# The chain of the last batch of a fused expert and attention kernel: other order, other engines and other buffers for some of its steps

## The diff under test

- The k and v projections come before those of q and the gate. Their four matmuls with the high part of the condition wait for that part alone, and the two with the low part for the low part. k and v have a semaphore of their own.
- In the last chain the outer products are written to the PSUM banks `pg`, free by then, instead of the SBUF tile `kv`, and the scans read them there.
- In the last chain the product of the gate, gamma and the centred values moves from GpSimd, where it stood behind a block of early scores, to VectorE ahead of the Newton steps, and reads the centred values in PSUM. Their copy to SBUF is dropped.
- In the last chain the two diagonal blocks are made on ScalarE.
- GpSimd splits the weights `w1` ahead of the last block of early scores, not behind it.
- The pooling matmul comes ahead of the transposes.
- Fillers: five more before the last down matmuls, two more before the projections, three instead of five before the transposes of the exponentials.

```diff
--- before.py
+++ after.py
...
@@ -559,8 +559,9 @@
                     early_scores(2 * pb - 1)
             mask_of(LAST)
             query_states(LAST, last=True)
+            pool.wait_ge(w1_hi_done, 1)
+            nc.gpsimd.tensor_tensor(w1_lo[:, :], w1_raw[:, :], w1_hi[:, :].bitcast(F32), ALU.subtract).then_inc(w1_lo_done, 1)
             early_scores(2 * LAST - 2)
-            scale_norm(LAST)
...
             scored = 0
-            pool.wait_ge(w1_hi_done, 1)
-            nc.gpsimd.tensor_tensor(w1_lo[:, :], w1_raw[:, :], w1_hi[:, :].bitcast(F32), ALU.subtract).then_inc(w1_lo_done, 1)
...
@@ -719,10 +718,11 @@
                     act.wait_ge(down_done, b * UNITS)
                     nc.scalar.activation(c_hi[:, :], acc[:, 0:T], ACT.Copy).then_inc(cond_hi, 1)
                 if n == 3:
-                    act.wait_ge(kvqg_ready, b)
+                    act.wait_ge(kv_ready, b)
                     nc.scalar.activation(v_hi[:, :], r0[:, T:2 * T], ACT.Copy).then_inc(v_hi_done, 1)
                     nc.scalar.activation(kT[:, :], r0[:, 0:T], ACT.Copy).then_inc(k_done, 1)
                 if n == 4:
+                    act.wait_ge(qg_ready, b)
                     nc.scalar.activation(qT[:, :], r1[:, 0:T], ACT.Copy, scale=HEAD_SCALE).then_inc(q_done, 1)
                     nc.scalar.activation(gT[:, :], r1[:, T:2 * T], ACT.Silu,
                                          bias=col[:, C_BG:C_BG + 1]).then_inc(gate_done, 1)
@@ -735,8 +735,16 @@
                                          scale=col[:, C_BETA:C_BETA + 1]).then_inc(betaT_done, 1)
                 if n == 8:
                     act.wait_ge(cen_ready, b)
-                    nc.scalar.activation(cenT[:, :], r1[:, 0:T], ACT.Copy).then_inc(cen_done, 1)
+                    if not last:
+                        nc.scalar.activation(cenT[:, :], r1[:, 0:T], ACT.Copy).then_inc(cen_done, 1)
                     nc.scalar.activation(sqT[:, :], r1[:, 0:T], ACT.Square).then_inc(sq_done, 1)
+                if n == 9 and last:
+
+                    g = nw[:, 3 * JT:4 * JT]
+                    act.wait_ge(rstd_step, pb * (RSTEPS + JT) + RSTEPS)
+                    for j in range(JT):
+                        nc.scalar.activation(diag[:, j * P:(j + 1) * P], ident[:, :], ACT.Copy,
+                                             scale=g[:, j:j + 1]).then_inc(rstd_step, 1)
                 if n == 10 and last:
...
-            def scan(m):
-                s = (m % 2) * 2 * T
+            def kv_slot(m, last):
+
+                return pg[m % 2][:, :] if last else kv[:, m % 2 * 2 * T:(m % 2 + 1) * 2 * T]
+
+            def scan(m, last):
                 vec.tensor_tensor_scan(state[:, m * 512:m * 512 + 512], const[:, K_DECAY:K_DECAY + 512],
-                                       kv[:, s:s + 512], 0.0, ALU.mult, ALU.add).then_inc(state_done, 1)
-
-            def outer(pb, m):
+                                       kv_slot(m, last), 0.0, ALU.mult, ALU.add).then_inc(state_done, 1)
+
+            def outer(pb, m, last):
 
                 dve.wait_ge(vb_ready, 4 * pb + m + 1)
-                s = (m % 2) * 2 * T
                 src = (r2, r0)[m % 2]
-                vec.tensor_tensor(kv[:, s:s + 512].rearrange("p (a t) -> p a t", a=2),
+                vec.tensor_tensor(kv_slot(m, last).rearrange("p (a t) -> p a t", a=2),
                                   src[:, :].rearrange("p (a t) -> p a t", a=2),
                                   kT[:, :].unsqueeze(1).broadcast_to((P, 2, T)), ALU.mult).then_inc(kv_done, 1)
...
-            def rstd_end(pb):
+            def rstd_end(pb, last):
 
                 h, a, c, g = (nw[:, k * JT:(k + 1) * JT] for k in range(4))
                 st = stepper(rstd_step, pb * (RSTEPS + JT) + 5)
                 for k in range(1, NEWTON):
                     newton(st, h, a, c, g_ret, g if k == NEWTON - 1 else g_ret)
-                for j in range(JT):
-                    vec.tensor_scalar(diag[:, j * P:(j + 1) * P], ident[:, :], g[:, j:j + 1], None,
-                                      ALU.mult).then_inc(rstd_step, 1)
+                if not last:
+                    for j in range(JT):
+                        vec.tensor_scalar(diag[:, j * P:(j + 1) * P], ident[:, :], g[:, j:j + 1], None,
+                                          ALU.mult).then_inc(rstd_step, 1)
...
                 if n == 4:
-                    outer(pb, 0)
-                    outer(pb, 1)
+                    outer(pb, 0, last)
+                    outer(pb, 1, last)
                     dve.wait_ge(kv_done, 4 * pb + 1)
-                    scan(0)
...
                     if not first:
+                        if n == 9 and last:
+
+                            dve.wait_ge(sq_done, b)
+                            dve.wait_ge(gammaT_done, b)
+                            vec.tensor_tensor(gammaT[:, :], gammaT[:, :], r1[:, 0:T], ALU.mult).then_inc(scaled_done, 1)
                         if n == 9:
...
-            def keep_busy(n):
+            def keep_busy(n, into=pu[1]):
 
                 for _ in range(n):
-                    mmul(pu[1][:, :], p_hi[:, 0:P], p_hi[:, :], start=True, stop=True)
+                    mmul(into[:, :], p_hi[:, 0:P], p_hi[:, :], start=True, stop=True)
...
             def chain(n, b, pb, middle=False):
                 if n == 2:
+                    fill(pb, 2)
+                    pe.wait_ge(cond_hi, b)
+                    kv_of = ((WK, r0[:, 0:T]), (WV, r0[:, T:2 * T]))
+                    for k, (at, dst) in enumerate(kv_of):
+                        mmul(dst, p_hi[:, at:at + P], c_hi[:, :], start=(k == 0), stop=False)
+                        mmul(dst, p_lo[:, at:at + P], c_hi[:, :], start=False, stop=False)
                     pe.wait_ge(cond_lo, b)
-                    for i, dst in ((WK // P, r0[:, 0:T]), (WV // P, r0[:, T:2 * T]), (WQ // P, r1[:, 0:T]),
-                                   (WGATE // P, r1[:, T:2 * T])):
+                    for k, (at, dst) in enumerate(kv_of):
+                        last = mmul(dst, p_hi[:, at:at + P], c_lo[:, :], start=False, stop=(k == 1))
+                    last.then_inc(kv_ready, 1)
+                    for i, dst in ((WQ // P, r1[:, 0:T]), (WGATE // P, r1[:, T:2 * T])):
                         last = project(i, dst)
-                    last.then_inc(kvqg_ready, 1)
+                    last.then_inc(qg_ready, 1)
...
                 if n == 12 and not middle:
                     fill(pb, 1)
                     pe.wait_ge(x2_done, b)
+                    mmul(r2[0:A, 0:T], projw[:, WPOOL:WPOOL + A], x2T[:, :], start=True, stop=True).then_inc(pre_ready, 1)
                     for j in range(JT):
                         last = nc.tensor.transpose(r1[:, j * P:(j + 1) * P], x2T[:, j * P:(j + 1) * P], ident[:, :])
                     last.then_inc(x2t_ready, 1)
-                    mmul(r2[0:A, 0:T], projw[:, WPOOL:WPOOL + A], x2T[:, :], start=True, stop=True).then_inc(pre_ready, 1)
...
                 if n == 15:
-                    fill(pb, 5)
+                    fill(pb, 3)
                     pe.wait_ge(exp_done, JT * pb + JT)
                     for j in range(JT):
                         for l in range(JT):
...
+                    if last and n == 0:
+                        pe.wait_ge(h_done, B * UNITS - 1)
+                        keep_busy(5, pu[0])
                     if n < 2 and not first:
                         down((b - 1) * UNITS, b - 1, UNITS - 2 + n)
                     if not first:
```

More of the change, by code:

```diff
@@ L241, in build @@
         hi_done, lo_done, down_done = sem("hi_done"), sem("lo_done"), sem("down_done")
-        cond_hi, cond_lo, kvqg_ready = sem("cond_hi"), sem("cond_lo"), sem("kvqg_ready")
+        cond_hi, cond_lo, kv_ready, qg_ready = sem("cond_hi"), sem("cond_lo"), sem("kv_ready"), sem("qg_ready")
         v_hi_done, v_lo_done, k_done, q_done, gate_done = (
@@ L1044, in chain @@
                 if n == 4:
-                    outer(pb, 0)
-                    outer(pb, 1)
+                    outer(pb, 0, last)
+                    outer(pb, 1, last)
                     dve.wait_ge(kv_done, 4 * pb + 1)
-                    scan(0)
+                    scan(0, last)
                 if n == 5:
                     dve.wait_ge(state_done, 4 * pb + 1)
-                    outer(pb, 2)
+                    outer(pb, 2, last)
                     dve.wait_ge(kv_done, 4 * pb + 2)
-                    scan(1)
+                    scan(1, last)
                 if n == 6:
                     dve.wait_ge(state_done, 4 * pb + 2)
-                    outer(pb, 3)
+                    outer(pb, 3, last)
                     dve.wait_ge(kv_done, 4 * pb + 3)
-                    scan(2)
+                    scan(2, last)
                 if n == 7:
                     dve.wait_ge(kv_done, 4 * pb + 4)
-                    scan(3)
+                    scan(3, last)
                     if last:
@@ L1153, in batch @@
                     if n == 9 and not first:
```

(2 more changed lines are left out.)

## The program it belongs to

```python
x = x + _L0_attn_ref(_L0_cond_ref(x, fside, prob, Wg, Wu, Wd, Sg, Su, Sd), Wq, Wk, Wv, Wg, bg, Wo, bo, ln_gamma, ln_beta)
x = x + _L0_ffn_ref(_L0_cond2_ref(x, W1, b1, v, itok), in_proj_w, in_proj_b, out_w, out_b, ...)

# cond: 8 gated experts and a shared one, all of them for every token
# attn (retention), from the output of cond:
Q, K, V = (split_heads(x @ W) for W in (Wq, Wk, Wv)); G = swish(x @ Wg + bg)
ret = einsum('bhts,bhsd->bhtd', (Q K^T / scale) * gamma_h ** (t - s) * (t >= s), V)
out = ((ret - mu) / sqrt(var + 1e-3) * ln_gamma + ln_beta) * G @ Wo + bo
# cond2: scores = tanh(hidden @ W1 + b1) @ v; a masked softmax over positions pools hidden
# ffn: attention over the 8 sequences at each position, layernorm, one of 8 experts by top-2, layernorm
```

## Baseline

| | |
|---|---|
| median of 3 runs | 617.26 us (616.61 to 618.84) |
| profiled execution | 617.76 us |
| its span | 616.0 us |
| busy, share of the span | PE 91%, PEld 81%, DVE 82%, ACT 46%, POOL 44% |
| chain that ended last, by engine | PE 50%, DVE 31%, issue 11%, POOL 5%, ACT 1% |

### Its profile

How to read it: one execution, slowest core, us unless ns; L and a number is a source line. 1 busy time by engine, 2 the same in 40 slices (tenths; PEclk the granted TensorE clock), 3 DMA queues, 4 the chain that set the end, 5 groups by cost and what they waited for, 6 DMA issues and landing times.

```text
span 616.0 us, 10957 instructions
## 1 busy us (share of the span) xinstructions
PE 559.2 (91%) x3862; PEld 496.0 (81%) x3862; DVE 502.1 (82%) x923; ACT 284.4 (46%) x526; POOL 271.9 (44%) x237
## 2 busy tenths in 40 slices
PE   6886999999999999999999999989877779998993
PEld 5786988989998998999899889979654657666762
DVE  5999888797888878878887888888574998887475
ACT  6673536535553644465365445536312024543441
POOL 3555123031514324271543438172674657849222
PEclk9998999999999999999999999999797997998998
DMA  8830000100100110111012011102470000000001
GB/s 279 290 127 0 2 0 19 43 1 15 40 22 0 34 61 0 32 45 34 0 51 77 0 43 42 51 0 60 149 313 1 0 1 1 1 1 1 1 18 52
DMA packets 17575, 29.33 MB, mean 48 GB/s; under 512 B 1664, under 2 KB 12168, under 8 KB 17552
## 3 DMA queue, kind: packets, MB, share of 16 engines
q1 hardware_dynamic: 17552, 29.04, 13.7%
HBM read 23.40 MB, written 5.64 MB: 47 GB/s over the span
## 4 chain that ended last, share of the span: by engine, by line
PE 50%; DVE 31%; issue 11%; POOL 5%; ACT 1%; DMA 1%; SPq 0%; DVEq 0%; ACTq 0%; POOLq 0%
DVE h_lo L944 5%; DVE state L986 4%; PE pu L295 4%; PE pu L297 4%; PE pu L296 4%; PE pg L295 4%; POOL state L491 4%; PE acc L295 3%; PE pg L297 3%; PE pg L296 3%; PE acc L296 3%; PE acc L297 3%; DVE hidden L959 3%; DVE kv L994 2%; DVE atn L1110 2%
## 5 line engine op out<-in xcount | busy, mean ns | idle before, releaser
L959 DVE SCALAR_TENSOR_TENSOR hidden<-hidden,coef,pu 128x512 f32<-128x512 f32 x144 | 106.0, 739 | 46.1 <-PE pu L297 29.3
L771 ACT ACTIVATE hidden<-pg 128x512 f32<-128x512 f32 x144 | 85.2, 597 | 112.9 <-PE pg L297 102.0
L944 DVE TENSOR_TENSOR h_lo<-hidden,h_hi 128x512 fp32r<-128x512 f32 x144 | 133.3, 927 | 1.5 <-DVE lnT L1005 0.2
L491 POOL TENSOR_TENSOR state<-state,qT 128x512 f32<-128x512 f32 x31 | 43.2, 1395 | 140.0 <-DVE state L986 140.0
L707 ACT ACTIVATE h_hi<-hidden 128x512 fp32r<-128x512 f32 x130 | 81.5, 627 | 44.9 <-DVE hidden L959 44.9
L295 PE MATMUL acc<-h_hi,w_hi 128*128 128x256 f32 x288 | 84.6, 294 | 4.3 <-DVE h_lo L944 4.3
L297 PE MATMUL acc<-h_hi,w_lo 128*128 128x256 f32 x288 | 81.5, 283 | 0.0
L296 PE MATMUL acc<-h_lo,w_hi 128*128 128x256 f32 x288 | 81.5, 283 | 0.0
L295 PE MATMUL pg<-x_hi,w_hi 128*128 (+1 forms) x270 | 81.2, 301 | 0.0
L295 PE MATMUL pu<-x_hi,w_hi 128*128 (+1 forms) x270 | 78.2, 290 | 0.5 <-DVE hidden L959 0.5
L297 PE MATMUL pg<-x_hi,w_lo 128*128 (+1 forms) x270 | 76.8, 285 | 0.0
(11 more groups left out here) (229 smaller groups left out, 1279.4 us busy)
## 6 DMA issues: line engine op xcount, KB each, us to landing
w_raw<-experts SPq DMA_DIRECT2D x5, 768.0 KB, 5.8
qkvp_scratch<-stage SPq DMA_DIRECT2D x7, 512.0 KB, 2.6
att<-qkvp_scratch SPq DMA_DIRECT2D x2, 1792.0 KB, 11.7
w_raw_third<-experts SPq DMA_DIRECT2D x3, 768.0 KB, 6.8
kq<-qkvp_scratch SPq DMA_DIRECT2D x2, 768.0 KB, 5.0
kq<-qkvp_scratch SPq DMA_DIRECT2D x2, 640.0 KB, 4.3
x_sb<-xT SPq DMA_DIRECT2D x9, 128.0 KB, 2.7
kq<-qkvp_scratch SPq DMA_DIRECT2D x2, 512.0 KB, 3.7
```

The lines of the kernel that those rows point to most:

```text
L491: nc.gpsimd.tensor_tensor(s, s, qT[:, :].unsqueeze(1).broadcast_to((P, 2, T)), ALU.mult).then_inc(qs_done, 1)
L771: nc.scalar.activation(hidden[:, s:s + 2 * T], pg[n % 2][:, :], ACT.Silu).then_inc(silu_done, 1)
L944: vec.tensor_tensor(h_lo[:, s:s + 2 * T], hidden[:, s:s + 2 * T], h_hi[:, s:s + 2 * T].bitcast(F32), ALU.subtract).then_inc(lo_done, 1)
L959: vec.scalar_tensor_tensor(out=hidden[:, s:s + 2 * T], in0=hidden[:, s:s + 2 * T], scalar=coef[:, bass.ds(b * NE + n // 2, 1)], in1=pu[n % ...
```

## Expected

No engine is full from about 436 us on; one chain of short steps bounds the end. Terms 3 + 1.2 + 0.3 + 0.7 + 1.7 + 0.5 = 7.4 us, less 1.2, gave 611.0 from 617.26 us; range 607.5 to 614.3.

## On the chip

Faster: a run takes 0.62% less time than it did.

The changed kernel takes 615.0 us (median of 20 runs, 612.43 to 618.63) against 618.43 us (20 runs, 615.62 to 622.33) for the kernel before: the medians are 3.4 us apart. The ratio on record, 0.9938 with an interval of 0.9918 to 0.9957, is not the quotient of the medians and gives 3.8 us (0.0062 x 618.43).

A forecast was written before the change was run, and what follows sets the result against it.

The forecast's parts named there:

- 1.2 us of price: Pooling stage: 1.2 us taken off for GpSimd's postponed work beside VectorE's steps and for clock that is not regained.
- 0.5 us for fillers: Before the transposes of the exponentials: two fillers fewer give 0.5 us.
- strongest way to no gain: Last chain: clock stays at 0.50, scans stay stretched, later early scores slow VectorE by 2 us; about 615 us.
- k and v first, at the full clock: Last chain's projections and eight spreading matmuls: about 3 us saved at full clock, under 1 us at the low one.
- Scans from PSUM: Last chain's scans beside GpSimd products: reading outer products from PSUM gives back about 1.2 us, if SBUF causes the clash.
- Square: Last chain: the square without the copy ahead of it gives 0.3 us.
- diagonal: Last chain: two diagonal halves, 1.27 us on VectorE, are worth some 0.7 us less on ScalarE.
- gamma: Last chain: the broadcast's reader waits 1.70 us for the gamma product; moved to VectorE, all of that goes.

## Looking back

### Why the prediction was wrong

The direction was right: the kernel became 3.4 us faster by the medians (618.43 to 615.0 us) and 3.8 by the ratio of 0.9938, where 6.3 us were forecast. The time lies 4.0 us above the forecast of 611.0 and above the range of 607.5 to 614.3 us. Of these 4.0 us, 1.2 are the start: the forecast was taken from 617.26 us, the median of three runs, and twenty runs gave 618.43. From 617.26 us the measured gain would have ended at 613.4 to 613.8 us, inside the range. The other 2.8 us are a gain that was too small, since the steps behind x2T (the last batch after its attention, transposed), for which 0.7 us more were allowed (1.2 us of price less 0.5 us for fillers), took 3.3 us more in the traces.

The prediction's strongest way to no gain named 615 us, and 615.0 was measured, but not for its reasons. It had the clock at 0.50, the scans still long, and GpSimd's later early scores slowing VectorE by 2 us. In the changed kernel the clock over the projections was 1.00 and the scans took 1.21 us; only the third came true, and behind it a low clock at the end of the chain. The equal number is chance.

**The main cause.** The change shortens the last chain, from the start of the last down matmuls up to the step that makes x2T, by 7.7 us (28.23 to 20.55 us in the traces) and lengthens the rest, from x2T to the first stored row of the last batch, by 3.3 us (10.96 to 14.27 us). The lengthening comes from the one part that looked like housekeeping: GpSimd's split of w1 was put ahead of its last block of early scores. The split needs a high part that ScalarE can only make when weights have been loaded, so GpSimd stood idle for 8.5 us in which its early scores would have cost the chain nothing (with them there, x2T came after 20.53 us, against 20.55), and did 11.8 us of work beside VectorE's pooling steps. There a VectorE product with both inputs in SBUF took 2.83 us instead of 1.08 and the next 2.35 instead of 0.95, each ending less than its own length behind the end of a GpSimd instruction. Of the 3.3 us, 1.4 came up to VectorE's copy of the transposed exponentials; the other 1.9 came behind it, where TensorE, idle for 3.14 us before, ran at a granted clock of 0.50. With GpSimd's work moved out of that stretch and nothing else changed, the stretch took 8.73 us with the clock at 1.00, and the kernel 610.41 us (4 runs of it, ratio to before 0.9895, interval 0.9864 to 0.9927): the time that was forecast was there to be had. With the split alone put back behind the early scores the stretch took 11.56 us: the second product was free again (0.95 us), but the first, which now came earlier, still met the split (2.76 us). The Trainium skill states the rule (SBUF — State Buffer, Who interferes with whom): a VectorE instruction with two SBUF inputs contends with a GpSimd instruction that reads SBUF, the later one blocks for the whole of the other, and a reduction never contends. The traces agree: 2.83 against 1.08 us for the product, 1.08 us either way for the reduction.

**k and v first, at the full clock: 3 us.** Up to the first scan it gave 3.1 us in the two profiled executions. The seven leading fillers gave 2.3 of it: without them the first scan began 8.00 us behind the start of the last down matmuls, with them 5.70, and in the kernel before 8.84. Those 0.8 us for the order of the projections are too few, since without fillers the down matmuls, too, ran at the low clock. From the split of the condition on, the order took 7.41 to 5.90 us at the low clock, 1.5 us, where the prediction had under 1. But the low clock of the kernel before was partly chance: with that code unchanged and the same idle time, another execution had the full clock and reached the first scan in 6.86 us. Against that one the change wins 1.2 us. So the term lay between 1.2 and 3.1 us in these executions, and the single trace behind the forecast gave its upper end.

**Scans from PSUM: 1.2 us.** It was more, 2.1 us from the first scan to the end of GpSimd's last query product (8.33 to 6.27). Two scans are shorter (1.21 us each now), and so are the last products of GpSimd (2.09 to 1.28) and VectorE (1.50 to 0.69), which overlap by only 0.15 us now. With the outer products put back to SBUF, x2T came 2.05 us later again. The mechanism was right, and it should have been applied to the rest of the chain: the postponed GpSimd work met the same exclusion.

**Square, diagonal, gamma.** 0.3, 0.7 and 1.7 us were forecast, 0.28, 0.58 and 1.61 measured. The diagonal on VectorE was long (1.27 us) since it too stood behind a GpSimd instruction. The gamma product moved alone, on the kernel before, took 1.67 us off the chain ahead of x2T, and the kernel ran in 616.31 us (ratio 0.9958, 0.9927 to 0.9988).

**Behind x2T: 0.5 us for two fillers, less 1.2 us.** This is the step that failed. The 0.5 us never showed, as TensorE waited for the exponentials anyway. (The trace of the kernel before had 2.43 us for five fillers, so 0.97 for two; the prediction took half of that without a reason.) The 1.2 us for GpSimd's postponed work and for clock not regained was mis-sized: against the same kernel with GpSimd kept free the price was 5.5 us (14.27 to 8.73), 3.6 up to VectorE's copy of the exponentials and 1.9 behind it, at the low clock (5.49 us; 3.60 with enough fillers, and 3.59 with GpSimd kept free). In the other direction, 2.2 us that were not forecast stood ready there (10.96 to 8.73 with GpSimd kept free). The price was a guess where the trace of the kernel before had the parts: a scan beside a GpSimd instruction waited for what was left of it, GpSimd's instructions there last about 2 us, and two VectorE products with SBUF inputs stand ahead of the path's steps.

**What does not add up exactly.** The chain is 4.4 us shorter by the traces and the rest behind it 0.5 us (138.5 to 138.0), but it began 2.2 us later; the two spans differ by 2.7 us, the medians by 3.4. A shorter chain in one trace was not always a faster kernel. With the split of w1 put back behind the early scores the chain was 2.7 us shorter than in the changed kernel and the median 0.2; with more fillers 2.1 and 0.6, and neither ratio (0.9944, 0.9959) is below 0.9938. With the scans from SBUF the chain was 0.2 us longer and the median 2.1. So the cause is shown in the traces, and in the whole time by the kernel with GpSimd kept free alone (608.12 to 612.54 us in 4 runs, against 612.43 to 618.63 in 20). Part of the difference is the clock elsewhere: the rest behind the stored row takes 137.7 to 139.1 us in six of the eight traces and 140.7 and 140.8 in two, where a stretch of 10 us had a granted clock of 0.66 (1.00 there in the changed kernel). The executions also differ before the chain: the first chain begins between 63.6 and 66.3 us in eight traces, whichever kernel it is. The new order of the projections may also cost the covered chains something: from the copy of the condition in the first chain to that in the last, the two traces with the old order have 374.8 and 374.9 us, the six with the new one 375.2 to 376.2. No run changed that order alone, so this stays open.

### What to carry to other kernels

When work on GpSimd is reordered, look not only at when its results are needed but at what VectorE does beside it: GpSimd's idle time is best spent where VectorE reads PSUM, and a wait put ahead of ready work moves that work into whatever comes next. A chain's gain must be followed to its last step, since an earlier arrival can meet a neighbour that a later one missed: in two traces 2 us won ahead of x2T became 0.2 us at the stored row. A gain in one trace must then be looked for in the medians, where two of the kernels measured here did not show it. And a low TensorE clock read in one trace is one draw; the same code had the full clock in another.

### What the runs showed of the hardware

- A two-element VectorE instruction from SBUF to SBUF (the count's copy) took 0.65 us beside a GpSimd instruction, ending within 0.02 us of its end, and 0.16 to 0.17 otherwise: the wait was what was left of the other engine's instruction.
- One PSUM operand frees a VectorE instruction of this: scans of 512 elements beside GpSimd products took 1.21 us from PSUM and 1.86 from SBUF.
- TensorE's granted clock over the same projections with the same gaps just ahead (1.37 and 0.93 us against 1.38 and 0.93) was 1.00 in one execution and 0.50 in another.
